# Gathers into the resident array directly, without the four buffers and SyncE's transfers

## The diff under test

The gathers write their 256 bytes per partition straight into their place in `xl`. The four buffers `xi`, the function `put` on SyncE with its 98 transfers, and the semaphores `x_put` go. GpSimd now waits, ahead of the gathers of a chunk, for the gathers of four chunks earlier (the same semaphore), and at the end of the stage for all of them; SyncE waits only for its stores of constants and flags.

```diff
--- before.py
+++ after.py
@@ -213,7 +213,6 @@
         upper = carve(P)
         ones = carve(P)
         pos_n = carve(NB * P * 2)
-        xi = [carve(TPC * F) for _ in range(4)]
         zero_row = carve(HI)
         n_slot = carve(4).bitcast(I32)
         n_slotf = carve(4)
@@ -344,7 +343,7 @@
         c_memset, c_zero, c_nat, c_wts, c_pool = sem("c_memset"), sem("c_zero"), sem("c_nat"), sem("c_wts"), sem("c_pool")
         c_din = sem("c_din")
         c_v, c_same, c_rows, c_out, c_tr, c_dst = sem("c_v"), sem("c_same"), sem("c_rows"), sem("c_out"), sem("c_tr"), sem("c_dst")
-        x_got, x_put = [sem(f"x_got{u}") for u in range(4)], [sem(f"x_put{u}") for u in range(4)]
+        x_got = [sem(f"x_got{u}") for u in range(4)]
         h_free, h_made, h_v, h_pe, h_tr, h_pos, h_out = (sem(f"h_{t}") for t in ("free", "made", "v", "pe", "tr", "pos", "out"))
         b_in, b_out = [sem(f"b_in{u}") for u in range(4)], [sem("b_out0"), sem("b_out1")]
         b_row_made = sem("b_row_made")
@@ -415,15 +414,7 @@
             sp.dma_start(same_d[0:EP].rearrange("(c k) -> c k", k=CH), n_same).then_inc(c_out, 16)
             sp.dma_start(srcf_d.rearrange("(c k) -> c k", k=CH), n_srcf).then_inc(c_out, 16)
 
-            def put(n, k, u):
-                sp.wait_ge(x_got[u], 64 * k + 64)
-                sp.nop(nofuse=True)
-                sp.dma_start(xl[:, bass.ds(n * (TPC * F), TPC * F)], xi[u]).then_inc(x_put[u], 16)
-
-            stepped(sp, [(put, 0)], NCH, 4)
             sp.wait_ge(c_out, 16 * OUT_EARLY)
-            for u in range(4):
-                sp.wait_ge(x_put[u], 16 * uses(u))
             phase_end(sp, 1)
 
 
@@ -532,12 +523,15 @@
 
             def gather_x(n):
                 u = n % 4
-                stored(gp, x_put[u], n, n // 4, depth=4)
+                if n >= 4:
+                    gp.wait_ge(x_got[u], 64 * (n // 4))
                 for j in range(TPC):
-                    fetch(xi[u][:, j * F:(j + 1) * F], x, index(dst_g, 0, n, j), x_got[u])
+                    fetch(xl[:, (n * TPC + j) * F:(n * TPC + j + 1) * F], x, index(dst_g, 0, n, j), x_got[u])
 
             for n in range(NCH):
                 gather_x(n)
+            for u in range(4):
+                gp.wait_ge(x_got[u], 64 * uses(u))
             phase_end(gp, 1)
```

## What the kernel has to compute

```python
for W, b in ((W0, b0), (W1, b1), (W2, b2)):
    xi = x[dst]                                   # 50,000 rows; 64 features in the first block
    xj = x[src]
    feat = jnp.concatenate([xi, xj - xi], axis=-1)
    msg = jax.nn.relu(feat @ W + b)
    agg = jax.ops.segment_max(msg, dst, num_segments=n)
    x = jnp.concatenate([x, where(isfinite(agg), agg, 0.0)], axis=-1)
# max over groups of 4 of the 256 features, residual, layer norm,
# then segment_sum(edge_weight * x[dst], src) @ weight + bias, normalised, residual, layer norm
```

## The kernel as it stood

| | |
|---|---|
| time, median of 3 runs | 3586.29 us (3569.23 to 3588.35) |
| the profiled execution's own time | 3581.06 us |
| its span | 3579.3 us |
| PE busy | 2099.6 us (59%) |
| DVE busy | 2322.7 us (65%) |
| ACT busy | 904.3 us (25%) |
| POOL busy | 2513.7 us (70%), 2369 instructions |
| POOL's share of the chain that ended last | 50% |
| gathers of x[dst] (L531), 392 | 379.4 us busy, mean 968 ns, 143.2 us idle before them |

### Its profile

How to read it: one execution, slowest core, us unless ns; L and a number is a source line. 1 busy time by engine, 2 the same in 40 slices (tenths; PEclk the granted TensorE clock), 3 DMA queues, 4 the chain that set the end, 5 groups by cost and what they waited for, 6 DMA issues and landing times.

```text
span 3579.3 us, 46411 instructions
## 1 busy us (share of the span) xinstructions
PE 2099.6 (59%) x7496; PEld 1075.4 (30%) x7496; DVE 2322.7 (65%) x4600; ACT 904.3 (25%) x1814; POOL 2513.7 (70%) x2369
## 2 busy tenths in 40 slices
PE   4980005777767777778899855444444443146663
PEld 1220002222223333333233255444444443012221
DVE  5991006777657777767778777666666663058886
ACT  0002304555543333321111122222222221012222
POOL 5777766777757777767777657777777777777720
PEclk9995557888878888867766755555555555567886
DMA  4629925666657888867777744444444443158874
GB/s 167 217 74 316 356 82 153 180 188 185 184 159 205 211 212 211 209 170 217 211 207 210 201 92 77 69 69 69 69 69 68 68 68 30 53 194 271 283 272 160
DMA packets 547314, 581.86 MB, mean 163 GB/s; under 512 B 332692, under 2 KB 351039, under 8 KB 547246
## 3 DMA queue, kind: packets, MB, share of 16 engines
q1 hardware_dynamic: 215530, 247.18, 23.5%
q10 hardware_dynamic: 212548, 260.06, 21.4%
q0 software_dynamic: 119168, 73.96, 15.4%
HBM read 336.87 MB, written 235.06 MB: 160 GB/s over the span
## 4 chain that ended last, share of the span: by engine, by line
POOL 50%; issue 22%; DMA 12%; PE 10%; DVE 4%; ACT 1%; SPq 1%; POOLq 1%; ACTq 0%; DVEq 0%
POOL work L531 30%; POOL agg L574 15%; POOL y_d L578 5%; DMA work<-agg 2%; PE psum L1080 2%; DMA out_dram<-work 2%; DMA work<-xpos,src_g 2%; PE psum L1015 2%; PE psum L1014 2%; PE psum L1003 1%; DMA work<-table,first_g 1%; DMA work<-table,last_g 1%; PE psum L976 1%; DVE work L1265 1%; DMA work<-in_x_dram 1%
## 5 line engine op out<-in xcount | busy, mean ns | idle before, releaser
L1265 DVE TENSOR_TENSOR_SCAN work<-work,psum 64x512 f32<-64x512 f32 x582 | 728.2, 1265 | 166.4 <-PE psum L1015 115.9
L574 POOL DMA_INDIRECT agg<-work x392 | 627.7, 1601 | 208.9 <-issue 102.4
L976 PE MATMUL psum<-ident,work 64*128 64x64 f32 x1960 | 243.1, 265 | 460.9 <-DVE work L1265 457.8
L578 POOL DMA_INDIRECT y_d<-xl,dst_s x392 | 391.1, 998 | 153.0 <-issue 114.7
L531 POOL DMA_INDIRECT work<-in_x_dram,dst_g x392 | 379.4, 968 | 143.2 <-issue 118.8
L531 POOL DMA_INDIRECT work<-table,last_g x392 | 370.0, 944 | 139.2 <-issue 115.2
L531 POOL DMA_INDIRECT work<-xpos,src_g x392 | 370.0, 944 | 134.3 <-issue 112.4
L531 POOL DMA_INDIRECT work<-table,first_g x392 | 370.0, 944 | 133.8 <-issue 115.5
L1080 PE MATMUL psum<-work,ident 128*128 128x512 f32 (+1 forms) x392 | 251.8, 802 | 291.8 <-DMA work<-agg 269.6
L976 PEld LDWEIGHTS psum<-ident,work 64*128 64x128 f32 x1960 | 183.9, 166 | 778.4 <-issue 778.4
L960 PE MATMUL psum<-ident,work 128*128 128x128 f32 x392 | 73.0, 317 | 402.0 <-ACT work L721 303.8
(11 more groups left out here) (155 smaller groups left out, 3531.6 us busy)
## 6 DMA issues: line engine op xcount, KB each, us to landing
work<-same_d SPq DMA_DIRECT2D x392, 128.0 KB, 3.3
work<-agg SPq DMA_DIRECT2D x96, 520.0 KB, 4.7
work<-in_x_dram ACTq DMA_DIRECT2D x72, 512.0 KB, 5.5
agg<-fill ACTq DMA_DIRECT2D x49, 520.0 KB
agg<-fill ACTq DMA_DIRECT2D x98, 260.0 KB
xpos<-work ACTq DMA_DIRECT2D x48, 528.0 KB, 5.0
part_d<-work ACTq DMA_DIRECT2D x98, 256.0 KB
table<-work ACTq DMA_DIRECT2D x196, 128.0 KB
```

Of the source, the lines that this page charges most:

```text
L574: gp.indirect_dma_start(agg_d[j % 2][:, :], bass.IndirectOffsetOnAxis(ap=add_i[m % 4][:, j:j + 1], axis=0), ga[m % 4][:, j * G:(j + 1) * G ...
L578: gp.indirect_dma_start(y1_d[:, :], index(dst_s, 0, chunk, j), xl[:, (chunk * TPC + j) * F:(chunk * TPC + j + 1) * F], None, bounds_check= ...
L976: last = nc.tensor.transpose(bank[:, j * F:(j + 1) * F], rows_t[0:F, j * P:(j + 1) * P], ident[0:F, 0:F])
L1265: v.tensor_tensor_scan(back(out_[0:F, :], l), back(flags[0:F, :], l), back(data[0:F, :], l), start, ALU.add, ALU.max).then_inc(done, 1)
```

## Forecast, written ahead of the run

The prediction took GpSimd's gathers to bound the first stage, with later stages only starting earlier. It took 14.8 + 3.5 = 18.3 us off 3586.3 us, giving 3568 us, range 3550 to 3582 us.

## On the chip

About level: a run takes 0.35% less time than it did.

The changed kernel takes 3571.76 us (median of 20 runs, 3566.41 to 3578.59); the kernel before took 3584.12 us in runs beside it (20 runs, 3569.23 to 3601.02). The ratio is 0.9965, with a 95% interval of 0.9955 to 0.9974: faster by 12.4 us, 0.35%. The prediction of 3568 us was 3.8 us too low; its gain of 18.3 us was half as large again as the measured one. The time lies nearer to the forecast than the gain does because the 18.3 us were counted from 3586.3 us, the median of three runs, and the kernel before now lies 2.2 us lower.

A forecast was written before the change was run, and what follows sets the result against it.

The forecast's parts named there:

- The gathers bound the stage: First stage: GpSimd's 392 gathers at a 1.25 us pace set its end; their gain is the stage's, up to about 50 us.
- The 14.8 us at the start go: First stage's start: GpSimd's only wait for a free buffer, after 16 gathers, disappears, saving 14.8 us.
- The rival, that the first gathers land late: Stage start: waiting on landings keeps most of the 14.8 us; about 3582 us; outcome "same" had chance 0.47.
- The other transfers were off the path: First stage: apart from the start wait and the tail, removing SyncE's 98 transfers saves nothing.
- A tail of 3.5 us goes at the end: First stage's end: time from SyncE's last transfer, by 531.8 us, to the next stage's first at 535.36 us, saved.
- The sum: Whole kernel: 14.8 us at the start plus 3.5 us at the first stage's end, 18.3 us or 0.51% saved.

## Afterwards

### Why the prediction was right on the gain's cause and wrong on its size

The main cause: in the kernel before, GpSimd, which bounds the first stage with its 392 gathers, stood still for 14.8 us at the start, because all four small buffers were full and SyncE's in-order queue reached the first transfer out of them only at 47.78 us. The change takes that wait away. With the wait alone removed, by eight buffers and all 98 transfers kept, the kernel ran at 0.9952 of the time before (0.9933 to 0.9970); the change itself at 0.9965 (0.9955 to 0.9974), 12.4 us. At the other end of the stage the change did not save the 3.5 us that were forecast, but lost 2.6 us.

- **The gathers bound the stage: right.** The last gather ended 13.2 us earlier (528.68 to 515.46 us) and the stage 10.6 us earlier, and the rest of the program was as long in both traces (3043.9 us).
- **The 14.8 us at the start go: right.** No wait replaced them. The new wait for the gathers of four chunks earlier cost nothing: it shows as two pieces of 0.3 us, the usual step between gathers. The rival, that the first gathers land late, did not come about. Of the 14.8 us the gathers' end shows 13.2: 0.3 us stay as the usual step, in that trace the gathers began 0.35 us later, and they were busy for 0.9 us more in all (380.3 against 379.4 us), most of it in one gather at 264.8 us that took 2.33 us, where the one at that time before had taken 1.61. In a second pair of traces it was 13.9 us.
- **The other transfers were off the path: right**, as far as the times resolve it: with all 98 kept and eight buffers, the gain was no smaller.
- **A tail of 3.5 us goes at the end: wrong, and it is the step that failed.** It rested on the last transfer being issued by 531.8 us and the next stage starting at 535.36 us, and took the one for the cause of the other. But SyncE was through its drain, the last step of each engine before it signals the end of the stage, at 533.5 us, and waited 1.8 us for GpSimd's drain, which ended 6.6 us after GpSimd's last gather. The transfers' landing ran in the shadow of that drain. And the change added a wait for all gathers ahead of the drain: the drain then opened 2.6 us later and took its 6.6 us after that. The gap on GpSimd between its last gather and the next stage's first grew from 7.4 to 10.0 us. With that wait put on SyncE instead, the gap was 7.4 us again; with GpSimd's drain left out and the wait kept, it was 3.4 us.
- **The sum** of the traces is 13.2 - 2.6 = 10.6 us instead of 14.8 + 3.5 = 18.3. The measured 12.4 us have an interval of 9.3 to 16.1 us: 10.6 lies in it, 18.3 does not, and the gain, 0.35%, stayed below half a per cent. That the time came within 3.8 us of the forecast, though the gain missed by 5.9, is luck: the forecast was counted from three runs of the kernel before, whose median lay 2.2 us above that of its 20 runs.

What would have shown it beforehand: the chain of waits through the end of the stage. In the kernel before it ends in GpSimd's drain (L190 is the drain in `phase_end`, L192 the instruction behind its wait for all engines), and no transfer out of the small buffers stands in it; the last row is the next stage's first transfer:

```profile
513.72 21.58 POOLq L190
535.29 0.02 issue
535.32 0.02 ACTq L192
535.33 0.03 issue
535.36 14.86 DMA work<-in_x_dram
```

The entry's length is no price: it opened with 12 gathers still to run, and what counts is its end after the last gather, 6.6 us. The Trainium skill, in "Perfetto Trace Analysis", section "Sequencer-only Instruction (DRAIN, etc)", draws the profiled window of such an instruction as opening after its semaphore wait. The trace agrees: after the change the entry opens at 518.0 us, 2.6 us after the last gather's end, and is 6.6 us long. With the wait on SyncE, SyncE's drain opened just as long after the last gather's end, so this is when the wait is over.

The wait for the gathers itself has to stand somewhere before the next stage reads the resident array. The Trainium skill, in "DMA: Bandwidth & Descriptors", section "Two DMAs through the same engine are not ordered", names the completion semaphore as the ordering that a kernel's author has; no run here left the wait out. What the runs show is that it need not stand in front of the drain: on SyncE it was met at 517.5 us, 4.0 us before GpSimd's drain ended.

Two things stay open. In the run with eight buffers the drain ended 4.2 us after the last gather instead of 6.6, and no run shows why. And no run shows the 2.6 us in the total time, since they are smaller than what these runs resolve; they are read from the traces.

### What to carry to other kernels

Before a transfer at the end of a stage is credited as saved time, look at which engine signals the end last: here the engine that issued the gathers was still in its drain, 1.8 us after the transfers were done. When a wait has to move to another engine, give it to one that is idle, and not to the one whose drain ends the stage, since the two then add up. A stall early in a stage, on the engine that bounds it, is worth nearly its full length there (13.2 of 14.8 us here), and more buffers removed it as well as a direct write did.

### What the runs showed of the hardware that was not expected

GpSimd's drain at the end of the first stage ended 6.6 us after its last indirect gather in three traces, and 4.2 us after it in one, with eight buffers, for a reason that stays open; behind the gathers of the next three stages it ended 6.5 to 7.0 us after the last one. It took the same 6.6 us (6593 ns, in two traces) when all gathers had already landed and GpSimd had issued nothing for 2.6 and 2.9 us, so it did not overlap the wait put ahead of it. ScalarE's and SyncE's drains in the same place took 13 and 7 ns.
